# One routing stage in place of two, and 16 bit parts in the first attention's projections

## The chip, the core and the metric

One core of a Trainium2 chip. Its engines run side by side and meet at semaphores: TensorE (PE, with PEld for its weight loads), VectorE (DVE), ScalarE (ACT), GpSimd (POOL) and SyncE (SP, which starts transfers). The metric is the device time of one run in microseconds; less is better.

## What is computed

A model of two layers over x of 4 x 1024 rows of 256. Each half layer is `x = x + layernorm(f(layernorm(x)))`:

```python
x = x + ln(linear_attention(ln(x)))    # q, k, v = three 256x256 projections; k, q through elu + 1
x = x + ln(moe0(ln(x)))                # shared expert (512 wide) + 8 routed experts, top 2, sigmoid weights normalised
x = x + ln(softmax_attention(ln(x)))
x = x + ln(moe1(ln(x)))                # shared expert (384 wide) + 8 routed experts (192 wide), top 2 of a softmax
```

The router of each mixture gives 8 logits a row; the two best experts are taken with weights from the logits:

```python
topk_p, topk_idx = jax.lax.top_k(probs, TOP_K)
y = jnp.einsum('tei,ehi->teh', h, wd)
routed = jnp.einsum('te,teh->th', w, y)
```

## The kernel before

Rows are kept in tiles of 128, so x is 32 tiles (T) of 128 x 256, held on chip all the time. The program is a chain of stages. Each stage is one block: every engine has its own hand-written order of work, semaphores order the engines against each other, and all engines meet between two blocks. Products need nearly fp32 accuracy, so an operand is cut into a high and a low part, and three matmuls (high x high, low x high, high x low) add up in PSUM. Nearly everywhere the parts are fp16, and the weights are multiplied by `W_SCALE` = 64 before they are cut; only the first attention cuts into parts of 32 bits (F32R, which TensorE reads as rounded fp32).

**First attention** (`linear_attention`, block from about 2 to 150 us). The weights are cut by ScalarE (L798) and VectorE (L638). Then 32 slots run over the tiles. In slot i TensorE turns tile i + 2 by two transposes (L810), makes six matmuls of 512 columns for k and v (`project_kv`, L822) and sums k by v of the tile before (`sum_kv`, L843); in every second slot it makes the scores of two tiles (`score`, L858), and in two of four slots six matmuls of 512 columns for q of four tiles (`project_q`, L833). VectorE normalises (L647), makes the low part (L655), adds the bias (L665), maps k and q (L675, L683) and divides scores (L700 to L708); ScalarE makes the high part (L767), and the exp and relu of k and q (L773 to L782). GpSimd meanwhile makes masks and clears two `blank` tiles (L616), which SP sends to `x_rows`.

**Routing of a mixture** (`mixture`), two blocks. `router_logits` turns and cuts all 32 tiles, two at a time, makes logits in four rounds of eight tiles, and after each round VectorE does `keep` (L2316 or L2320), `maxima` (L2326) and `find` (L2332). Then `route` gives each row's two choices a slot in a list sorted by expert: GpSimd makes constants (L2099 to L2107); VectorE makes one-hot choices (L2134 to L2140), the weights of the choices (L2145 to L2159) from an exp of ScalarE (L2121); TensorE counts rows before a row and in a tile by two fp32 matmuls of 256 columns (L2115, L2116); VectorE then runs one instruction after the other, each waiting for the one before: scans over tiles (L2166), expert by expert, tiles of each expert (L2169 to L2174), slots (L2175 to L2184) and, last, the expert of each tile of the sorted list (L2186 to L2197).

**Shared expert** (`shared_expert`), the next block. TensorE starts on its own with `up` (L1814) for tile 0 and 1, from parts of x that the router left; it has two buffers of each result, so it needs the hidden low part of tile 0 (L1775) for its first `down`. VectorE normalises three tiles (L1760), and then in each slot one part of the routed weights (`cut_low`, L1785, after ScalarE's `cut_high`, L1737), `multiply` (L1768) and `hidden_low` (L1775). ScalarE copies normalised rows (`again`, L1722), loads its table for Silu (L1727), and does `silu`, `cut_high` and `hidden_high`. GpSimd adds slot tails (weights and row numbers, L1702) and writes each tile to `x_rows` at its slots by two indirect transfers (L1708). The routed experts follow in their own block and read `x_rows` and `expert_of`.

Of the kernel before, what the change touches and what calls it, by code (L numbers as in the profile page):

```python
# [4 lines left out]
F32 = mybir.dt.float32  # L5
# [487 lines left out]
def linear_attention(core, x_dram, w_dram, qkv_high, qkv_low, bias_q_col, bias_kv_row, zero_drams, coming):  # L493
# [10 lines left out]
    with Phase(nc, "la") as ph:  # L504
# [7 lines left out]
        xt_high = [ph.sb(f"xt_high{h}", [P, KD, G * P], F32R) for h in range(GROUPS_B)]  # L512
        xt_low = [ph.sb(f"xt_low{h}", [P, KD, G * P], F32R) for h in range(GROUPS_B)]
# [51 lines left out]
        with ph.block() as block:  # L565
# [61 lines left out]
            def _(dve):  # L627
# [23 lines left out]
                def low(i, w):  # L651

                    dve.wait_ge(s["high"], i + 1)
                    h, u = w // G % GROUPS_B, w % G
                    nc.vector.tensor_tensor(xt_low[h][:, :, u * P:(u + 1) * P],  # L655
                                            turn_ps[w % 2][:, 0:D].rearrange("p (k t) -> p k t", k=KD),
                                            xt_high[h][:, :, u * P:(u + 1) * P].bitcast(F32), ALU.subtract)\
                        .then_inc(s["low"], 1)

                def add_bias(i, j):  # L660
# [4 lines left out]
                    nc.vector.tensor_tensor(kv_lin[j][:, :, 0:P],  # L665
                                            kv_proj_ps[j][:, :].rearrange("p (k c) -> p k c", c=P),
                                            bias_kv[:, :].rearrange("p (k c) -> p k c", c=P), ALU.add)\
# [93 lines left out]
            def _(act):  # L761
# [15 lines left out]
                def parts_q(g, m):  # L777
                    act.wait_ge(s["q_projected"], g * KD + (m + 1))
                    ge(act, s["q_done"], g * KD + (m - 1))
                    nc.scalar.activation(q_exp[m][:, :], q_ps[:, :], ACT.Exp, bias=bias_q[:, m:m + 1])\  # L780
                        .then_inc(s["q_expd"], 1)
                    nc.scalar.activation(q_relu[m][:, :], q_ps[:, :], ACT.Relu, bias=bias_q[:, m:m + 1])\  # L782
# [13 lines left out]
                for k in range(KD):  # L796
                    act.wait_ge(w_in[k], 16)
                    nc.scalar.activation(qkv_high[:, k, :], given[:, k, :], ACT.Copy).then_inc(w_high_done, 1)  # L798
# [839 lines left out]

def shared_expert(core, name, w, x_rows, r, w_next, next_dram, filled):
# [11 lines left out]
    with Phase(nc, name) as ph:  # L1651
# [12 lines left out]
        next_high, next_low = ph.sem("next_high"), ph.sem("next_low")  # L1664

# [19 lines left out]
        with ph.block() as block:  # L1685
# [68 lines left out]
            def _(dve):  # L1754
# [34 lines left out]
                def slot(k, u):  # L1789
# [261 lines left out]
class Routing:  # L2051

    def __init__(self, ph):
        self.slots = ph.sb("slots", [P, T, 2], I32)
        self.tail = ph.sb("tail", [P, T, 2, ROW - D])
        self.row_of = self.tail[:, :, :, 0].bitcast(I32)
        self.weights = self.tail[:, :, :, 1]

        self.expert_of = ph.sb("expert_of", [P, SLOT_TILES // WORD], I32)


def route(core, name, r, normalise, top, index):

    nc = core.nc
    with Phase(nc, name) as ph:
        index_f = ph.sb("index_f", [P, T, 2])
        expert_iota = ph.sb("expert_iota", [P, E])
        tile_iota = ph.sb("tile_iota", [P, SLOT_TILES])  # L2070
        chosen = [ph.sb(f"chosen{c}", [P, T, E]) for c in range(2)]
        both = ph.sb("both", [P, T, E])
        before = ph.sb("before", [P, P])
        ones = ph.sb("ones", [P, P])
        total = ph.sb("total", [P, T, E])
        running = ph.sb("running", [P, T, E])
        count_i = ph.sb("count_i", [P, E], I32)
        n_tiles = ph.sb("n_tiles", [P, E])
        ends = ph.sb("ends", [P, E])
        starts = ph.sb("starts", [P, E])  # L2080
        slot = ph.sb("slot", [P, T, E])
        picked = ph.sb("picked", [P, T, E])
        slot_f = ph.sb("slot_f", [P, T, 2])
        passed = ph.sb("passed", [P, SLOT_TILES, E])
        expert_f = ph.sb("expert_f", [P, SLOT_TILES])
        packed = ph.sb("packed", [P, SLOT_TILES // 2])
        fours = ph.sb("fours", [P, SLOT_TILES // 4])
        shifted = ph.sb("shifted", [P, T, E])
        expd = ph.sb("expd", [P, T, E])
        denom = ph.sb("denom", [P, T, E])  # L2090
        sums = ph.sb("sums", [P, T])
        rank_ps, total_ps = ph.ps(), ph.ps()
        masks, counted = ph.sem("masks"), ph.sem("counted")
        chain, exp_ready, exp_done, both_done = ph.sem("chain"), ph.sem("exp_ready"), ph.sem("exp_done"), ph.sem("both")

        with ph.block() as block:  # L2096
            @block.gpsimd
            def _(pool):
                nc.gpsimd.memset(ones[:, :], 1.0).then_inc(masks, 1)  # L2099
                nc.gpsimd.memset(before[:, :], 1.0).then_inc(masks, 1)  # L2100
                nc.gpsimd.iota(expert_iota[:, :], pattern=[[1, E]], base=0, channel_multiplier=0,
# [347 lines left out]
```

## Time and profile before

| what | value |
|---|---|
| median of 3 runs | 1916.97 us (1915.84 to 1918.26) |
| profiled execution, its time | 1918.57 us |
| profiled execution, span of instructions | 1916.8 us (1.77 us lie around it) |
| TensorE busy | 1633.0 us (85%) |
| VectorE busy | 1435.4 us (75%) |
| ScalarE busy | 1094.9 us (57%) |
| GpSimd busy | 425.5 us (22%) |
| mean granted TensorE clock | 0.919 of 2.4 GHz |

Busy shares are means over stages that follow each other. A stage is read by itself: at which moments does TensorE stand still there, and what ends the wait. A timeline row gives start and duration in microseconds, engine, line, operation, result and operands, how many instructions are merged (x2), and in brackets the idle time before it with what ended it. Where instructions overlap in the engine, the distance between starts is what one costs, and it is less than its duration.

### The profile page before, as it was taken

What the parts mean: (1) busy time and instruction counts of PE and PEld (TensorE: products, weight loads), DVE (VectorE), ACT (ScalarE), POOL (GpSimd) and SP (SyncE); (2) the same over time, 40 slices, a digit from 0 to 9 for tenths busy, and PEclk for the clock granted to TensorE, in tenths of its full rate; (3) what the DMA queues carried; (4) which work ended last, traced back from release to release, by engine and by line L of the source; (5) the groups of instructions that cost most, each with busy time, mean ns of one, the idle gap of its engine ahead of it and who ended that gap; (6) DMA issues with size and microseconds to landing.
All of it is one profiled execution on the core that took longest, in us unless ns stands there. A gap on an engine that the chain in (4) does not pass through costs nothing. (4 is left out here: it accounts for less than half of the span.)

```text
span 1916.8 us, 42092 instructions
## 1 busy us (share of the span) xinstructions
PE 1633.0 (85%) x15122; PEld 940.0 (49%) x15122; DVE 1435.4 (75%) x2782; ACT 1094.9 (57%) x2216; POOL 425.5 (22%) x547
## 2 busy tenths in 40 slices
PE   6987569989999992768999999999997856999960
PEld 4765469956666661321222222222223646977750
DVE  6766877744444447959999999999991887756658
ACT  3335535523333333515999999999997453544423
POOL 2000246512222223220000000000000025844432
PEclk9998679999999996877999999999998977999985
DMA  8410035511111114421121121121002303444436
GB/s 329 177 36 7 1 114 167 164 58 60 59 59 57 62 37 157 127 90 45 34 63 45 39 63 40 45 57 44 19 13 93 131 1 92 140 124 129 129 120 206
DMA packets 113107, 164.47 MB, mean 86 GB/s; under 512 B 20294, under 2 KB 89804, under 8 KB 110604
## 3 DMA queue, kind: packets, MB, share of 16 engines
q1 hardware_dynamic: 97388, 117.85, 20.7%
q0 software_dynamic: 15520, 43.93, 6.1%
q8 instruction: 130, 2.13, 0.5%
q14 instruction: 69, 0.57, 0.1%
HBM read 89.07 MB, written 72.37 MB: 84 GB/s over the span
## 5 line engine op out<-in xcount | busy, mean ns | idle before, releaser
L1522 DVE TENSOR_REDUCE sa_row_max<-psum 128x1 f32<-128x1024 f32 x512 | 582.5, 1212 | 13.1 <-PE psum L1404 13.0
L1505 ACT ACTIVATE sa_probs<-psum 128x512 f32<-128x512 f32 x1024 | 549.6, 597 | 38.9 <-PE psum L1455 29.5
L1404 PE MATMUL psum<-v_k_max,v_q_stack 48*128 48x512 f16 x1024 | 301.9, 399 | 24.1 <-DVE sa_row_max L1522 16.2
L1435 PE MATMUL psum<-sa_probs,sa_v_now 128*32 128x256 f32 (+1 forms) x3840 | 321.5, 407 | 0.1
L1455 PE MATMUL psum<-v_q_stack,sa_k_main 49*128 49x512 f16 x1024 | 310.2, 385 | 2.4 <-ACT sa_probs L1505 1.4
L1999 PE MATMUL psum<-m0w_all,m0fx_xt_high 128*128 x568 | 193.4, 382 | 0.6 <-DVE m0fx_xt_low L1931 0.6
L1455 PEld LDWEIGHTS psum<-v_q_stack,sa_k_main 49*128 49x128 f16 x1024 | 64.6, 94 | 223.4 <-ACT sa_probs L1505 209.0
L1435 PEld LDWEIGHTS psum<-sa_probs,sa_v_now 128*32 128x32 f32 x3840 | 75.7, 108 | 190.3 <-issue 100.5
L1945 DVE TENSOR_TENSOR m0fx_ht_low<-psum,m0fx_ht_high 128x512 f16<-128x512 f32 x71 | 49.1, 692 | 134.4 <-ACT m0fx_ht_high L1913 134.4
L1328 POOL TENSOR_SCALAR sa_max_half<-sa_o_sb 128x128 f16<-128x128 f32 x32 | 9.3, 290 | 554.2 <-ACT sa_o_sb L1496 554.2
L1907 ACT ACTIVATE m0fx_gate<-psum 128x512 f32<-128x512 f32 x71 | 42.4, 597 | 152.7 <-PE psum L1999 152.7
L1890 POOL DMA_INDIRECT y_rows<-m0fx_y_sb,m0s_all x71 | 68.3, 961 | 274.0 <-DVE m0fx_y_sb L1952 274.0
L1999 PE MATMUL psum<-m0w_all,m0fx_xt_low 128*128 x284 | 108.5, 382 | 0.0
L1999 PE MATMUL psum<-m0w_all,m0fx_ht_high 128*128 x568 | 104.6, 273 | 0.2 <-DVE m0fx_ht_low L1945 0.2
L1814 PE MATMUL psum<-y,m0s_all 128*128 128x128 f16 x1536 | 93.3, 222 | 9.5 <-PEq L2096 9.5
L1814 PEld LDWEIGHTS psum<-y,m0s_all 128*128 128x128 f16 x1536 | 90.7, 99 | 10.9 <-issue 10.2
L1890 POOL DMA_INDIRECT y_rows<-m1fx_y_sb,m1fx_x_in x71 | 68.3, 962 | 94.4 <-DVE m1fx_y_sb L1952 94.4
L1999 PE MATMUL psum<-m1w_all,m1fx_xt_high 128*128 x284 | 82.4, 332 | 0.3 <-DVE m1fx_xt_low L1931 0.3
L1708 POOL DMA_INDIRECT x_rows<-m0fs_x_in,m_slots x64 | 72.9, 1139 | 42.4 <-ACT m0fs_x_in L1722 27.3
L1999 PEld LDWEIGHTS psum<-m0w_all,m0fx_xt_high 128*128 128x128 f16 x568 | 56.0, 99 | 53.2 <-issue 2.7
L1404 PEld LDWEIGHTS psum<-v_k_max,v_q_stack 48*128 48x128 f16 x1024 | 54.9, 94 | 54.8 <-DVE sa_row_max L1522 46.6
L1814 PE MATMUL psum<-y,m1s_all 128*128 128x128 f16 x1152 | 70.9, 221 | 9.4 <-PEq L2096 9.4
(355 smaller groups left out, 3377.5 us busy)
## 6 DMA issues: line engine op xcount, KB each, us to landing
x_rows<-la_blank SPq DMA_DIRECT2D x18, 1032.0 KB, 7.9
v_q_stack<-q_scratch SPq DMA_DIRECT2D x192, 64.0 KB, 2.4
m0s_all<-x_rows SPq DMA_DIRECT2D x71, 129.0 KB, 2.0
m1fx_x_in<-x_rows SPq DMA_DIRECT2D x71, 129.0 KB, 2.3
m0fs_stage<-in_up SPq DMA_DIRECT2D x16, 512.0 KB, 3.9
m0g_got<-y_rows SPq DMA_DIRECT2D x32, 256.0 KB, 3.8
o_scratch<-sa_o_sb POOLq DMA_DIRECT2D x32, 256.0 KB, 2.5
wo_o_in<-o_scratch SPq DMA_DIRECT2D x32, 256.0 KB, 3.6
```

Of the source, the lines that this page charges most:

```text
L1328: nc.gpsimd.tensor_scalar(max_half[n % 2][:, :], o_sb[n % 2][:, 0:P], 1.0 / MAX_SCALE, 1.0, ALU.mult, ALU.mult).then_inc(s["max_rounded"], 1)
L1404: nc.tensor.matmul(mx_ps[m % 2][:, half * 512:(half + 1) * 512], q_stack[h][side:side + ROWS, head, qt * P:(qt + 1) * P], k_max[side:side ...
L1435: last = nc.tensor.matmul(o_ps[32 * g:32 * g + 32, cols], v_now[:, kt, kv, :], probs[(GROUPS * step + g) % 16][:, cols], start=(kt == 0), ...
L1455: nc.tensor.matmul(st_ps[bank_of(at)][:, :], k_main[rows, kv, kt * P:(kt + 1) * P], q_stack[h][rows, kv * GROUPS + g, :], start=True, stop ...
L1505: nc.scalar.activation(probs[at % 16][:, :], st_ps[bank_of(at)][:, :], ACT.Exp, scale=0.25 / (QK_SCALE * QK_SCALE)).then_inc(s["expd"], 1)
L1522: nc.vector.tensor_reduce(row_max[n % 2][:, at % QT, column:column + 1], mx_ps[m % 2][:, :], AX.X, ALU.max).then_inc(s["maxed"], 1)
L1708: pool.indirect_dma_start(flat_rows, bass.IndirectOffsetOnAxis(ap=r.slots[:, i, c:c + 1], axis=0), x_in[i % HELD][:, c, :], None)\
L1814: last = nc.tensor.matmul(out, left(a, k), right(b, k), start=(m == 1), stop=(m == 3 * blocks))
L1890: pool.indirect_dma_start(y_rows, bass.IndirectOffsetOnAxis(ap=x_in[i % ROWS_HELD][:, D:D + 1].bitcast(I32), axis=0), y_sb[i % 2][:, :], N ...
L1907: nc.scalar.activation(gate[j][:, :], gate_ps[j][:, 0:F], ACT.Silu, scale=1.0 / W_SCALE)\
L1945: nc.vector.tensor_tensor(ht[j][1][0:ROWS, :, :], blocks(ht_ps[0:ROWS, 0:KF * P]), ht[j][0][0:ROWS, :, :], ALU.subtract).then_inc(s["ht_lo ...
L1999: last = nc.tensor.matmul(out, left(a, k), right(b, k), start=(m == 1), stop=(m == 3 * stop_at))
```

## The change

The projections' parts become fp16: `qkv_high`, `qkv_low`, `xt_high` and `xt_low`. The weights carry the factor 64, taken out when the results are read. No instruction of the first attention is added or removed. In the mixtures, `router_logits` and `route` become one block, `routing`. Its constants are made by GpSimd at the block's beginning. The one-hot choices of the first 24 tiles (`EARLY`) are made before the last `keep`, those of the last 8 after the last `find`; the count is made in two parts, from fp16 operands. One scan over all experts and tiles, with a factor that is 0 at each expert's first tile, takes the place of eight; the slots come out of fewer steps. The weights of the choices (`vector_weights`) move to the beginning of VectorE's part of `shared_expert`, before its first three normalisations, and the experts of the sorted tiles (`vector_experts`) behind those; GpSimd there waits for the weights.

```diff
 # linear_attention
-        xt_high = [ph.sb(f"xt_high{h}", [P, KD, G * P], F32R) for h in range(GROUPS_B)]
-        xt_low = [ph.sb(f"xt_low{h}", [P, KD, G * P], F32R) for h in range(GROUPS_B)]
+        xt_high = [ph.sb(f"xt_high{h}", [P, KD, G * P], F16) for h in range(GROUPS_B)]
+        xt_low = [ph.sb(f"xt_low{h}", [P, KD, G * P], F16) for h in range(GROUPS_B)]
...
-                    nc.vector.tensor_tensor(qkv_low[:, k, :], given[:, k, :], qkv_high[:, k, :].bitcast(F32),
-                                            ALU.subtract).then_inc(w_low_done, 1)
+                    nc.vector.scalar_tensor_tensor(out=qkv_low[:, k, :], in0=given[:, k, :], scalar=W_SCALE,
+                                                   in1=qkv_high[:, k, :], op0=ALU.mult, op1=ALU.subtract)\
...
-                    nc.vector.tensor_tensor(kv_lin[j][:, :, 0:P],
+                    nc.vector.scalar_tensor_tensor(out=kv_lin[j][:, :, 0:P],
...
+                                                   scalar=1.0 / W_SCALE,
...
 # shared_expert, GpSimd, then VectorE
+                pool.wait_ge(ending.weighted, 1)
                 for i in range(n):
...
+                ending.vector_weights(dve)
                 for i in range(3):
                     norm(i)
+                ending.vector_experts(dve)
                 slots(dve, slot)
...
 # RoutingEnd.vector_weights (normalise), each step waiting for the one before
+            nc.vector.tensor_scalar(self.denom[:, :, :], r.expd[:, :, 0:2], 1.0, None, ALU.add).then_inc(step, 1)
+            nc.vector.reciprocal(r.weights[:, :, :], self.denom[:, :, :]).then_inc(step, 1)
+            nc.vector.tensor_tensor(self.sums[:, :], r.weights[:, :, 0], r.weights[:, :, 1], ALU.add).then_inc(step, 1)
+            nc.vector.reciprocal(self.sums[:, :], self.sums[:, :]).then_inc(step, 1)
+        nc.vector.tensor_tensor(r.weights[:, :, :], given, self.sums[:, :].unsqueeze(2).to_broadcast([P, T, 2]),
...
 # RoutingEnd.vector_experts: the six steps of L2186 to L2197, unchanged
...
 # routing, GpSimd, behind its two instructions for shift
+                nc.gpsimd.memset(all_ones[:, :], 1.0).then_inc(s["masks"], 1)
+                nc.gpsimd.memset(before[:, :], -1.0).then_inc(s["masks"], 1)
+                nc.gpsimd.memset(going_on[:, :, :], 1.0).then_inc(s["masks"], 1)
+                nc.gpsimd.iota(expert_iota[:, :], pattern=[[1, E]], base=0, channel_multiplier=0,
+                nc.gpsimd.iota(r.tile_starts[:, :], pattern=[[P, SLOT_TILES]], base=0, channel_multiplier=0,
+                nc.gpsimd.iota(r.row_of, pattern=[[P, T], [B * N, 2]], base=0, channel_multiplier=1)\
...
+                nc.gpsimd.memset(going_on[:, :, 0:1], 0.0).then_inc(s["masks"], 1)
+                nc.gpsimd.affine_select(out=before[:, :], in_=before[:, :], compare_op=ALU.is_ge, fill=0.0, base=0,
...
 # routing, TensorE, behind the logits
+                for n, (first, last) in enumerate(((0, EARLY), (EARLY, T))):
+                    pe.wait_ge(s["both_done"], n + 1)
+                    nc.tensor.matmul(rank[:, :, first:last], before[:, :], both[:, :, first:last], start=True, stop=True)
+                    nc.tensor.matmul(total[:, :, first:last], all_ones[:, :], both[:, :, first:last], start=True,
...
 # routing, VectorE (choose: a cast of the indices, two compares, one addition)
+                choose(0, 0, EARLY)
                 keep(NG // ROUND - 1)
                 maxima(NG // ROUND - 1)
                 find(NG // ROUND - 1)
+                choose(1, EARLY, T)
+                if not r.normalise:
+                    nc.vector.tensor_tensor(shifted[:, :, :], top[:, :, :], top[:, :, 0:1].to_broadcast([P, T, E]),
...
+                then(nc.vector.tensor_tensor_scan(running[:, :, :].rearrange("p e t -> p (e t)"),
...
+                then(nc.vector.tensor_scalar(needed[:, :], running[:, :, T - 1], (P - 1) / 2, TO_TILES, ALU.add, ALU.add))
+                then(nc.vector.tensor_scalar(needed[:, :], needed[:, :], TO_TILES, None, ALU.subtract))
+                then(nc.vector.tensor_tensor_scan(r.ends[:, :], all_ones[:, 0:E], needed[:, :], 0.0, ALU.mult, ALU.add))
+                then(nc.vector.tensor_tensor(starts[:, :], r.ends[:, :], needed[:, :], ALU.subtract))
+                then(nc.vector.tensor_tensor(slot[:, :, :], rank, running[:, :, :], ALU.add))
+                then(nc.vector.tensor_tensor(slot[:, :, :], slot[:, :, :],
+                                             starts[:, :].unsqueeze(2).to_broadcast([P, E, T]), ALU.add))
+                for c in range(2):
+                    last = nc.vector.tensor_tensor(picked[:, c, :, :], chosen[:, c, :, :],
+                                                   slot[:, :, :].rearrange("p e t -> p t e"), ALU.mult)
+                then(last)
+                then(nc.vector.tensor_reduce(slot_f[:, :, :].rearrange("p c t -> p (c t)"),
...
+                then(nc.vector.tensor_copy(r.slots[:, :, :], slot_f[:, :, :].rearrange("p c t -> p t c")))
```

## Rows read from the trace of the kernel before

**Rows 1.** Timeline of VectorE (start us, us) round the first mixture's routing.

```profile
240.71 0.20 DVE L2316 SCALAR_TENSOR_TENSOR m0rl_logits<-psum,m0rl_bias 128x64 f32<-128x64 f32 x1
...
242.65 0.16 DVE L2332 FIND_INDEX8 m0l_index<-m0l_top,m0rl_logits 128x8 uint32<-128x8 f32 x1
244.59 0.20 DVE L2134 CAST m0r_index_f<-m0l_index 128x64 f32<-128x64 uint32 x1 [1.78 <-POOL m0r_before L2107]
244.82 0.76 DVE L2136 TENSOR_TENSOR m0r_chosen<-m0r_expert_iota,m0r_index_f 128x256 f32<-128x256 f32 x2
...
246.73 0.20 DVE L2147 TENSOR_SCALAR m0r_denom<-m0r_expd 128x64 f32<-128x64 f32 x1 [0.48 <-ACT m0r_expd L2121]
...
248.19 0.23 DVE L2151 TENSOR_TENSOR m_tail<-m_tail,m0r_sums 128x64 f32<-128x64 f32 x1
...
248.91 1.10 DVE L2166 TENSOR_TENSOR_SCAN m0r_running<-m0r_ones,m0r_total 128x32 f32<-128x32 f32 x8
...
250.66 0.18 DVE L2173 TENSOR_TENSOR_SCAN m0r_ends<-m0r_ones,m0r_n_tiles 128x8 f32<-128x8 f32 x1
...
254.48 0.20 DVE L2184 CAST m_slots<-m0r_slot_f 128x64 int32<-128x64 f32 x1
...
255.50 0.75 DVE L2188 TENSOR_REDUCE m0r_expert_f<-m0r_passed 128x72 f32<-128x576 f32 x1
...
256.97 0.17 DVE L2197 SCALAR_TENSOR_TENSOR m_expert_of<-m0r_fours 128x9 int32<-128x9 f32 x1
257.73 1.38 DVE L1760 TENSOR_SCALAR m0fs_x_in<-x,mean_var,rstd 128x256 f32<-128x256 f32 x4 [0.59 <-PEq L2096]
262.40 1.23 DVE L1785 SCALAR_TENSOR_TENSOR m0w_all<-m0fs_stage,m0w_all 128x1024 f16<-128x1024 f32 x1 [3.29 <-ACT m0w_all L1737]
```

**Rows 2.** Timeline of TensorE, same stretch: the shared expert's first matmuls and first `down`.

```profile
257.73 7.97 PE L1814 MATMUL psum<-y,m0s_all 128*128 128x128 f16 x96 [9.49 <-PEq L2096]
265.71 0.28 PE L1814 MATMUL psum<-m0s_all,m0fs_ht_high 128*128 128x256 f16 x1
```

**Rows 3.** Timeline of ScalarE, start of the first shared expert.

```profile
258.94 1.28 ACT L1727 ACT_TABLE_LOAD   x1
...
261.31 1.06 ACT L1737 ACTIVATE m0w_all<-m0fs_stage 128x1024 f16<-128x1024 f32 x1 [0.23 <-DMA m0fs_stage<-in_up]
```

**Rows 4.** Timeline of VectorE, second mixture: routing weights begin, first `cut_low`.

```profile
1586.92 0.42 DVE L2157 TENSOR_REDUCE m1r_sums<-m1r_expd 128x32 f32<-128x256 f32 x1 [0.48 <-ACT m1r_expd L2121]
...
1587.76 0.23 DVE L2159 TENSOR_TENSOR m_tail<-m1r_expd,m1r_sums 128x64 f32<-128x64 f32 x1
...
1601.75 0.56 DVE L1785 SCALAR_TENSOR_TENSOR m1w_all<-m1fs_stage,m1w_all 128x384 f16<-128x384 f32 x1 [2.69 <-ACT m1w_all L1737]
```

**Rows 5.** Timeline of TensorE in the second mixture: first `down` of the shared expert.

```profile
1603.98 0.28 PE L1814 MATMUL psum<-m1s_all,m1fs_ht_high 128*128 128x256 f16 x1 [0.60 <-DVE m1fs_ht_low L1775]
```

**Rows 6.** Timeline, first attention: one `project_kv` and the matmul behind it.

```profile
99.06 0.48 PE L822 MATMUL psum<-w_qkv_high,la_xt_high 128*128 128x512 f32 x1
...
100.53 0.61 PE L843 MATMUL psum<-la_kv_lin,la_k_map 128*128 128x129 f32 x4
```

**Rows 7.** Timeline of TensorE in the second attention's projections, which use 16 bit parts.

```profile
760.96 0.20 PE L1119 MATMUL psum<-m0g_weights_high,m0g_xt_high 128*128 128x64 f16 x1
...
765.98 0.39 PE L1110 MATMUL psum<-m0g_xt_high,m0g_weights_high 128*128 128x512 f16 x1
...
767.07 0.38 PE L1110 MATMUL psum<-m0g_xt_low,m0g_weights_high 128*128 128x512 f16 x1
```

**Rows 8.** Waits of TensorE from 13 to 150 us: total us, times, longest.

```profile
PE psum L843 <- DVE la_k_map L675: 7.4, 7, 1.9
PE psum L810 <- DVE la_xhat L647: 5.5, 6, 2.5
```

**Rows 9.** Timeline of VectorE, one normalisation beside GpSimd's clearing of `blank`.

```profile
18.81 3.00 DVE L647 TENSOR_SCALAR la_xhat<-x,mean_var,rstd 128x256 f32<-128x256 f32 x1
```

**Rows 10.** Timeline of GpSimd, the same moment.

```profile
18.08 3.57 POOL L616 MEMSET la_blank<- 128x2064 f32 x2
```

More of the change, by code:

```diff
@@ L1636, in vector_low, with __init__ @@
             .then_inc(self.low_done, 1)
+class Routing:
+    def __init__(self, ph, normalise):
+        self.normalise = normalise
+        self.slots = ph.sb("slots", [P, T, 2], I32)
+        self.tail = ph.sb("tail", [P, T, 2, ROW - D])
+        self.row_of = self.tail[:, :, :, 0].bitcast(I32)
+        self.weights = self.tail[:, :, :, 1]
+        self.expert_of = ph.sb("expert_of", [P, SLOT_TILES // WORD], I32)
+        self.expd = ph.sb("expd", [P, T, E])
+        self.ends = ph.sb("ends", [P, E])
+        self.tile_starts = ph.sb("tile_starts", [P, SLOT_TILES])
@@ L2209, in router_logits @@
     AHEAD = 2
+    EARLY = T - ROUND * G
+    TO_TILES = 1.5 * 2.0 ** 23 * P
     xt = core.xt
     with Phase(nc, name) as ph:
+        top = ph.sb("top", [P, T, 8])
+        index = ph.sb("index", [P, T, 8], mybir.dt.uint32)
+        expert_iota = ph.sb("expert_iota", [P, E])
+        chosen = ph.sb("chosen", [P, 2, T, E])
+        both = ph.sb("both", [P, E, T], F16)
+        index_f = ph.sb("index_f", [P, T, 2])
+        all_ones = ph.sb("all_ones", [P, P], F16)
+        before = ph.sb("before", [P, P], F16)
+        going_on = ph.sb("going_on", [P, E, T])
+        running = ph.sb("running", [P, E, T])
+        needed = ph.sb("needed", [P, E])
+        starts = ph.sb("starts", [P, E])
+        slot = ph.sb("slot", [P, E, T])
+        picked = ph.sb("picked", [P, 2, T, E])
+        slot_f = ph.sb("slot_f", [P, 2, T])
+        shifted = ph.sb("shifted", [P, T, E])
         bias = ph.sb("bias", [P, E])
@@ L2217, in router_logits @@
         logit_ps = [ph.ps() for j in range(2)]
-        s = {n: ph.sem(n) for n in ("bias_in", "shifted", "xhat_done", "xhat_second", "turned", "high", "low", "logged", "kept", "maxed", "found")}
+        rank_ps, total_ps = ph.ps(), ph.ps()
+        rank, total = (ps[:, 0:E * T].rearrange("p (e t) -> p e t", e=E) for ps in (rank_ps, total_ps))
+        s = {n: ph.sem(n) for n in ("bias_in", "shifted", "xhat_done", "xhat_second", "turned", "high", "low", "logged", "kept", "maxed", "found",
+                                    "masks", "indexed", "matched", "both_done", "counted", "exp_ready", "expd", "slotted")}
         def turned(j):
@@ L2290, in _ @@
                     nc.scalar.activation(part(g, 0), turned(g % BANKS), ACT.Copy).then_inc(s["high"], 1)
+                if r.normalise:
+                    act.wait_ge(s["maxed"], NG // ROUND)
+                    nc.scalar.activation(r.expd[:, :, :], top[:, :, :], ACT.Exp, scale=-1.0).then_inc(s["expd"], 1)
+                else:
+                    act.wait_ge(s["exp_ready"], 1)
+                    nc.scalar.activation(r.expd[:, :, :], shifted[:, :, :], ACT.Exp).then_inc(s["expd"], 1)
             @block.vector
@@ L2349, in mixture @@
+                then(nc.vector.tensor_copy(r.slots[:, :, :], slot_f[:, :, :].rearrange("p c t -> p t c")))
 def mixture(core, nc, name, F, shared, normalise, bias_row, up_r, down_r, x_rows, y_rows, filled):
     with Phase(nc, name) as ph:
-        r = Routing(ph)
+        r = Routing(ph, normalise)
         with Phase(nc, name + "w") as pw:
             w = Weights(pw, E, F)
-            with Phase(nc, name + "l") as pl:
-                top = pl.sb("top", [P, T, 8])
-                index = pl.sb("index", [P, T, 8], mybir.dt.uint32)
-                router_logits(core, name + "rl", shared.router, bias_row, top, index)
-                route(core, name + "r", r, normalise, top, index)
+            routing(core, name + "r", shared.router, bias_row, r)
```

231 lines of the change are left out of this document (92 added, 139 removed).

## The prediction

> **What bounds the kernel now.** I read the page's busy shares first, then the windows and timelines of the stages that the edits touch. The page's chain of waits that ended last goes back only over the last stage, so it says nothing on these. The stages follow each other with a meeting of all engines between them: what a stage loses is paid in full, and what one saves is kept only if no later stage waits for something else. Two places matter.
>
> *Between the last logit and the shared expert* one engine works at a time. VectorE ends the last `find` at 242.81, waits 1.78 us for GpSimd's constants, and runs its chain until 257.14; the meeting costs 0.59 more, and the shared expert begins at 257.73 [rows 1]. TensorE does nothing in the 9.49 us before its first matmul there [rows 2]. Nothing covers this chain: 257.73 - 242.81 = 14.92 us are on the path, and what is cut from them comes off the time.
>
> *In the first attention* TensorE is busy most of the time, but not alone on the path. It waits 7.4 us for mapped k and 5.5 us for normalised tiles [rows 8], and in both cases the work that it waits for hangs on its own projections two steps earlier. So its saving counts in part.
>
> **Routing, removed and added.** I price the new chain of the first mixture from the old rows. Two compares of 256 elements take 0.76 us, so 0.34 for one behind another and 0.42 for the last; with the hand-over of 0.03 to 0.04 us that the row of the cast shows (0.20 long, next start after 0.23) a step of 256 costs 0.46. An instruction of 8 elements costs 0.18 + 0.03 = 0.21 and a reduction of 576 elements 0.75 [rows 1].
>
> - Choices of 24 tiles, ahead of the last `keep`: cast 0.23, two compares of 192 elements 0.62, addition 0.30: 1.15 us. `keep` began at 240.71 without idle time before it [rows 1], so this is paid in full.
> - Choices of 8 tiles behind the last `find`: cast 0.21, compares of 64 elements 0.39, addition 0.22: 0.82.
> - Count: two fp16 matmuls of 64 columns, of the kind that takes 0.20 us [rows 7], and two hand-overs between engines: 0.5 (bounds 0.3 to 0.7).
> - One scan of 256 elements. The trace has none so long. From 8 elements (0.18) it would be 0.18 + 248 x 0.0012 = 0.48, if I take the slope from the duration of 0.21 that a scan of 32 has in the row of eight (1.10 us, of which seven distances of 0.127). If those distances are mostly elements it is about 0.70. I take 0.70; bounds 0.45 and 1.1 (eight scans as before).
> - Four steps of 8 elements, 0.84; two of 256, 0.92; two products 0.80; a reduction of 512 elements 0.72; the cast 0.23: 3.51.
> - The meeting, 0.59.
>
> The sum is 1.15 + 0.82 + 0.5 + 0.70 + 3.51 + 0.59 = 7.27 in place of 14.92: 7.65 us saved. New operands with a stride, such as `both` written across and `slot` read across, could cost more: doubling the addition and the products would take back 1.4. The second mixture runs the same code with one more subtraction of 256 elements, which falls into the count's 0.5; I take 7.5 there.
>
> On the scan there is a rule. The Trainium skill (DVE: opcode table, instruction layouts, handler registers and perf-mode slots, section 6) says that the built-in scan runs at half throughput. No row here shows a long scan; the distance of 0.127 us between scans of 32 agrees with it better than their duration does. With it the chain is the 7.27 us of my sum, without it 7.05.
>
> **What the shared expert gives back.** The moved steps are the weights, 246.73 to 248.42 and a hand-over, 1.72 us, and the experts, 254.71 (the cast before them at 254.48 with its hand-over) to 257.14, 2.43 us [rows 1]. VectorE would begin at the stage's start S with weights to S + 1.7, normalise to S + 2.8, do the experts to S + 5.2 and the fourth normalisation to S + 5.6. Before, it sat idle 3.29 us until `cut_low` at 262.40, which is S + 4.67 [rows 1], behind ScalarE's `cut_high` at S + 3.58, which itself waited for a transfer [rows 3]. ScalarE's copies and, behind them, its table load at S + 1.21 move by 1.7, to S + 2.9 [rows 3]; then come the table (1.28), `silu`, and `cut_high` at S + 4.75, done at S + 5.8. So `cut_low` starts at S + 5.83, 1.15 late. TensorE's 96 matmuls end at S + 7.97 and its first `down` followed at once [rows 2]: it will wait 1.15 us, and since it has no slack behind that, this stays. GpSimd's first transfer moves by 1.7 too, but its pace of two transfers a tile is shorter than TensorE's work on a tile; no cost.
>
> In the second mixture the weights are 1586.92 to 1587.99, 1.07 us, with the hand-over [rows 4]; S is 1597.68 (the idle 2.69 before 1601.75, less 1.38 of normalising). VectorE is done at S + 1.07 + 1.04 + 2.43 + 0.35 = S + 4.89, against `cut_low` at S + 4.07: 0.82 late. TensorE already waited 0.60 there for `hidden_low` [rows 5], so all 0.82 is paid.
>
> **Projections.** A group of six matmuls of 512 columns takes 100.53 - 99.06 = 1.47 us in 32 bit parts [rows 6]. In 16 bit parts five distances take 767.07 - 765.98 = 1.09, and a sixth 0.22: 1.31 [rows 7]. That is 0.16 a group, and 32 groups for k and v and 16 for q make 7.7 us of TensorE. The other engines' edits change the arithmetic of an instruction, not its count or size, and each stays one pass over the same elements: nothing either way. How much of 7.7 counts? In four slots TensorE makes six groups. Two of them (k and v in the third and fourth slot) lie beside a run from ScalarE's maps over VectorE's normalisation to mapped k, on which TensorE then waits [rows 8]; four count: 0.64 for four tiles, 5.1 for 32. Less the beginning and the boundaries between batches, where VectorE is late, I take 4.5, with bounds of 0 (VectorE takes over wholly) and 7.7.
>
> **GpSimd's constants.** They now run at the router's beginning, beside VectorE's first normalisations. A normalisation beside a clearing of `blank` took 3.00 us, and ended with GpSimd's 3.57 us [rows 9, 10]. The constants are smaller; blocking them all out would be at most some 1.3 us a mixture (they made VectorE wait 1.78 before, with the meeting in it [rows 1]). VectorE then waits for ScalarE's first high part anyway, so I take 0.2 each; bounds 0 and 1.3.
>
> **The sum.** 7.65 + 7.5 - 1.15 - 0.82 + 4.5 - 0.4 = 17.3 us. The profiled execution of 1918.57 us becomes 1901.3 (its span of 1916.8 becomes 1899.5); it lies 1.6 above the median of the runs, so the median, 1916.97, becomes 1899.7.
>
> **Rivals.**
> - *The projections were hidden.* If VectorE and ScalarE set every slot, the 4.5 is 0: 1904.2. For it: the waits of rows 8. Against it: these waits are short beside the stage's 137 us.
> - *All of the moved work is paid* in the shared expert, 1.72 + 2.43 and 1.07 + 2.43 in place of 1.97: 5.7 us more, 1905.4. For it: VectorE is in order, and TensorE has no slack. Against it: 3.29 us of idle time in rows 1.
> - *GpSimd blocks VectorE* for all of its constants: 2 x 1.1 us more than I took, 1901.9. For it: rows 9 and 10. Here the Trainium skill speaks against the change (SBUF — State Buffer, section Who interferes with whom): the two engines share a pair of ports, locked for a whole instruction, and a scalar form of VectorE may need it. Rows 9 and 10 agree.
> - *TensorE is the path in every slot*: 7.7 in place of 4.5, 1896.5.
> - *Slower: TensorE's clock.* If shorter groups leave TensorE idle more often and its granted clock falls from 2.4 to 1.2 GHz, a group of 1.31 us becomes some 2.6. Of the 48 groups, 14 at the low clock would eat the whole 17.3 us; half of the groups would make it 1931, and all of them 1962. Against it: the fp16 projections of rows 7 run at the high clock (0.22 us for 512 columns) right after waits.
> - *The change does not do what it says*, because something else holds the shared expert back: 1917. The 9.49 us of rows 2 exclude it nearly.
>
> **How the numbers follow.** Forecast 0.63; projections hidden 0.13; all moved work paid 0.07; GpSimd 0.05; TensorE everywhere 0.05; clock 0.03; no effect 0.04. The time is 1899.7 us. The range goes from 1894 (all of 7.7 and a scan and hand-overs at their low bounds) to 1907 (the worst of the hidden cases, with strides at double). About 0.2% of this kernel, 3.8 us, is what a measurement can tell from no change; only the last two cases come near it: faster 0.93, same 0.04, slower 0.03.
>
> **What would show it.** Right: the shared expert begins about 7.3 us after the last `find` would have ended before; TensorE waits about 1.1 us before its first `down` in the first mixture; groups in the first attention take 1.31 us and the attention ends 4 to 5 us earlier. Wrong: the scan or the crosswise additions above 1 us; a normalisation at the router's start longer than 1 us; more stretches of half clock between 13 and 150 us; waits of TensorE for mapped k that grow by as much as its groups shrink.

## The result

The changed kernel takes 1906.64 us (median of 4 runs, 1904.44 to 1908.79) against 1916.40 beside it: 0.9948 of the time, 95% interval 0.9931 to 0.9965, which is 10.0 us less (6.7 to 13.2). Run once more later it took 1905.59 against 1917.28, 0.9930 (0.9916 to 0.9945): 13.4 us less by that ratio, 11.7 by the medians. I had forecast 1899.7, 17.3 us less, with a range from 1894 to 1907.

The stretch of a stage below runs from its first TensorE instruction to that of the next. Windows of the kernel before, then of the changed one, one profiled execution each (start and end, us, busy time of PE, PEld, DVE, ACT and POOL, then the granted clock, the DMA share and GB/s):

```profile
219.10:257.69 38.59, 21.06 (x324) 18.08 (x324) 33.25 (x170) 16.24 (x32) 1.13 (x6) 0.63 0.01 2
257.69:392.79 135.10, 130.63 (x1920) 125.63 (x1920) 93.88 (x160) 72.75 (x129) 79.65 (x96) 0.98 0.53 160
...
1480.35:1559.03 78.68, 53.41 (x401) 41.98 (x401) 65.67 (x185) 34.74 (x67) 16.12 (x14) 0.89 0.28 92
1559.03:1597.65 38.62, 21.69 (x324) 19.46 (x325) 32.85 (x168) 16.39 (x32) 1.12 (x6) 0.59 0.00 1
1597.65:1700.17 102.52, 97.80 (x1440) 93.87 (x1440) 69.75 (x160) 55.06 (x129) 76.54 (x96) 0.98 0.44 133
```

```profile
11.96:147.48 135.52, 112.82 (x608) 71.15 (x608) 99.19 (x275) 51.67 (x128) 13.00 (x26) 0.94 0.44 172
...
216.95:248.77 31.82, 18.79 (x324) 16.15 (x324) 28.96 (x150) 16.14 (x32) 1.68 (x8) 0.71 0.01 2
248.77:384.71 135.94, 130.99 (x1921) 125.99 (x1921) 97.57 (x171) 72.59 (x129) 82.50 (x96) 0.98 0.53 159
...
739.52:838.03 98.51, 69.49 (x424) 29.99 (x424) 75.66 (x224) 49.37 (x94) 18.53 (x27) 0.79 0.40 121
...
1472.96:1553.28 80.32, 54.70 (x400) 42.18 (x401) 66.36 (x185) 35.17 (x68) 16.84 (x19) 0.88 0.26 90
1553.28:1585.91 32.63, 20.64 (x324) 18.62 (x324) 29.37 (x151) 16.00 (x31) 0.71 (x4) 0.60 0.01 2
1585.91:1689.42 103.51, 97.87 (x1440) 93.95 (x1440) 73.07 (x169) 54.94 (x129) 76.60 (x96) 0.98 0.45 132
```

The same stretches, in us, from the windows of one profiled execution of each kernel:

| stretch | before | changed | again | projections alone | routing alone | all three amendments |
|---|---|---|---|---|---|---|
| first attention | 139.36 | 135.52 | 138.48 | 135.44 | 136.02 | 134.64 |
| routing, mixture 1 | 38.59 | 31.82 | 32.15 | 38.60 | 32.15 | 31.21 |
| shared expert 1 | 135.10 | 135.94 | 136.03 | 135.41 | 135.93 | 135.04 |
| first gathering | 96.88 | 98.51 | 96.19 | 98.35 | 95.90 | 95.46 |
| second residual | 78.68 | 80.32 | 80.55 | 78.89 | 79.05 | 79.64 |
| routing, mixture 2 | 38.62 | 32.63 | 32.30 | 38.37 | 32.03 | 32.10 |
| shared expert 2 | 102.52 | 103.51 | 103.45 | 102.50 | 103.38 | 103.66 |

The routing stretches win 6.8 and 6.0 us, the shared experts give back 0.84 and 0.99. The shared experts are stable: 135.90 to 136.06 and 103.38 to 103.51 us in all eight profiles that leave their code as the change made it. The routing stretches scatter more, 31.82 to 32.87 and 32.03 to 33.41 us with the same routing code; the longest of the second, 33.40 and 33.41, have the lowest granted clock, 0.50. So the two gains hold to about 1 us. The first attention holds to less: one program took 135.52 and 138.48 there, so the 3.84 us that it seems to win can't be read from a pair of profiles.

VectorE's chain in the first mixture (timeline; it answers to [rows 1]):

```profile
238.41 0.19 DVE L2326 CAST m0r_index_f<-m0r_index 128x48 f32<-128x48 uint32 x1
...
239.30 0.99 DVE L2334 TENSOR_TENSOR m0r_both<-m0r_chosen 128x192 f16<-128x192 f32 x1
239.92 0.42 DVE L2297 SCALAR_TENSOR_TENSOR m0r_logits<-psum,m0r_bias 128x64 f32<-128x64 f32 x1
...
242.27 0.17 DVE L2326 CAST m0r_index_f<-m0r_index 128x16 f32<-128x16 uint32 x1
...
242.88 0.44 DVE L2334 TENSOR_TENSOR m0r_both<-m0r_chosen 128x64 f16<-128x64 f32 x1
243.70 0.69 DVE L2354 TENSOR_TENSOR_SCAN m0r_running<-m0r_going_on,psum 128x256 f32<-128x256 f32 x1 [0.38 <-PE psum L2246]
...
246.16 1.10 DVE L2365 TENSOR_TENSOR m0r_picked<-m0r_chosen,m0r_slot 128x256 f32<-128x256 f32 x2
247.29 0.69 DVE L2368 TENSOR_REDUCE m0r_slot_f<-m0r_picked 128x64 f32<-128x512 f32 x1
248.01 0.20 DVE L2370 CAST m_slots<-m0r_slot_f 128x64 int32<-128x64 f32 x1
248.80 0.20 DVE L1677 TENSOR_SCALAR m0fs_denom<-m_expd 128x64 f32<-128x64 f32 x1 [0.59 <-PEq L2182]
```

The scan is 0.69, as priced. The crosswise 16 bit addition (it writes across the order in which its result is kept) of 192 elements is 0.99, where two compares of as many take 0.63, and `keep` behind it takes 0.42 in place of 0.20. The early choices are 1.51 us, the late ones with the count 1.43, the rest from the scan's start 5.10 with the meeting: with 0.22 for `keep`, 8.26 in place of 14.92.

TensorE's first `down` in the two shared experts (timeline):

```profile
257.73 0.28 PE L1899 MATMUL psum<-m0s_all,m0fs_ht_high 128*128 128x256 f16 x1 [0.61 <-DVE m0fs_ht_low L1858]
...
1593.17 0.28 PE L1899 MATMUL psum<-m1s_all,m1fs_ht_high 128*128 128x256 f16 x1 [1.45 <-DVE m1fs_ht_low L1858]
```

A wait of 0.61 stands where there was none [rows 2], and 0.60 has become 1.45 [rows 5]. What stands ahead of VectorE's first `cut_low`, in the first and in the second mixture (timelines of ScalarE and VectorE):

```profile
253.38 1.05 ACT L1820 ACTIVATE m0w_all<-m0fs_stage 128x1024 f16<-128x1024 f32 x1
253.90 0.41 DVE L1843 TENSOR_SCALAR m0fs_x_in<-x,mean_var,rstd 128x256 f32<-128x256 f32 x1
254.46 1.23 DVE L1868 SCALAR_TENSOR_TENSOR m0w_all<-m0fs_stage,m0w_all 128x1024 f16<-128x1024 f32 x1
...
1589.81 0.52 ACT L1820 ACTIVATE m1w_all<-m1fs_stage 128x384 f16<-128x384 f32 x1
1590.41 0.62 DVE L1843 TENSOR_SCALAR m1fs_x_in<-x,mean_var,rstd 128x256 f32<-128x256 f32 x1
1590.95 0.54 DVE L1868 SCALAR_TENSOR_TENSOR m1w_all<-m1fs_stage,m1w_all 128x384 f16<-128x384 f32 x1
```

In the first mixture two rows are late together: ScalarE's `cut_high` ends at 254.43, and VectorE's fourth normalisation, behind the six expert steps, at 254.31. In the second, `cut_high` ends at 1590.33 and `cut_low` follows VectorE's normalisation at once: there VectorE's row alone is late.

The second router's start (timeline; before, then changed):

```profile
1558.24 1.38 DVE L2298 TENSOR_SCALAR m1rl_xhat<-x,mean_var,rstd 128x256 f32<-128x256 f32 x4 [3.19 <-PEq L272]
```

```profile
1552.00 1.87 DVE L2279 TENSOR_SCALAR m1r_xhat<-x,mean_var,rstd 128x256 f32<-128x256 f32 x4 [3.18 <-PEq L272]
...
1552.77 0.31 POOL L2197 MEMSET m1r_going_on<- 128x256 f32 x1
```

The four normalisations took 1.38 before and take 1.87 now; GpSimd's constants run beside them. The delay comes ahead of the router's first transposes, with which the window of the second residual stage ends: from the first normalisation to them it is 1559.03 - 1558.24 = 0.79 us before and 1553.28 - 1552.00 = 1.28 now. So 0.5 of the 1.6 us that the second residual stage seems to lose are the constants'.

A group of six in the first attention (timeline; answers to [rows 6]):

```profile
91.56 0.38 PE L827 MATMUL psum<-w_qkv_high,la_xt_high 128*128 128x512 f16 x1
...
92.86 0.61 PE L848 MATMUL psum<-la_kv_lin,la_k_map 128*128 128x129 f32 x4
```

1.30 us in place of 1.47, as priced.

### The profile page after: what moved, and what is told of

It is laid out like the page before. It is cut to its first block and busy times, and to the rows that moved or that the text cites. A ratio compares the mean times of both kernels' runs of the same rounds, so it can differ in the third digit from the quotient of the medians.

```text
span 1907.1 us, 42049 instructions
## 1 busy us (share of the span) xinstructions
PE 1627.4 (85%) x15122; PEld 913.5 (48%) x15122; DVE 1435.0 (75%) x2765; ACT 1093.8 (57%) x2216; POOL 429.7 (23%) x551
## 5 line engine op out<-in xcount | busy, mean ns | idle before, releaser
L1527 DVE TENSOR_REDUCE sa_row_max<-psum 128x1 f32<-128x1024 f32 x512 | 582.5, 1216 | 12.2 <-PE psum L1409 12.1
L2084 PE MATMUL psum<-m0w_all,m0fx_ht_low 128*128 x284 | 77.4, 273 | 0.0
```

Source lines behind the costliest of these rows:

```text
L1527: nc.vector.tensor_reduce(row_max[n % 2][:, at % QT, column:column + 1], mx_ps[m % 2][:, :], AX.X, ALU.max).then_inc(s["maxed"], 1)
L2084: last = nc.tensor.matmul(out, left(a, k), right(b, k), start=(m == 1), stop=(m == 3 * stop_at))
```

## The experiments

My theory: the two parts add; the chain is longer than priced because of strides; the shared expert gives back through ScalarE's late copies and table load; the projections count for less than 4.5 us; the losses further on are clock, not change. The rivals stand in the expectations.

**Each part alone.** The kernel before with the 16 bit projections; the changed kernel with the 32 bit ones.

> The kernel before with the 16 bit projections alone. If the two parts of the change act separately, the first attention's stretch (first transposes to the first ones of the next stage) shrinks from 139.4 to about 135.5 us, the first transposes start 0.4 to 0.8 us later as in the changed kernel, and the time falls by 2 to 3 us, to 1913.5 to 1915. If the other engines hold the attention and its shrinking came from elsewhere, the stretch stays near 139 and the time at 1916.5. If my priced 4.5 us arrive whole: 1912.

> The changed kernel with the 32 bit projections put back, so the routing alone. If the parts act separately: router and routing 31.8 and 32.6 us in place of 38.6 and 38.6, the shared experts 0.8 to 1.0 us longer each, 10.9 us less up to there, and a time of 1906 to 1909, depending on what the stages behind give back. If the later stages' losses (1.6 us each in the first gathering and the second residual stage) belong to the routing edits, they are there again; if they come from where the stages lie against the stretches of half clock, they are of another size here.

Projections alone: 0.9992 (0.9982 to 1.0002), 1.5 us less (3.5 less to 0.4 more). Routing alone: 0.9937 (0.9923 to 0.9950), 12.1 us less (9.6 to 14.8). Routing carries nearly all of it, with 1904.87 us a little below the 1906 to 1909 that I expected. The sum, 13.6 us, lies within the interval of the repetition, so the two parts can add; the time with the projections alone, 1916.10, does not tell their 2 us from nothing. The first gathering took 98.35 us with the projections alone and 95.90 with the routing alone, so its 1.6 us need not be the routing's.

**The attention, distance by distance.** No stretch of half clock fell between 11 and 118 us in the run with the routing alone (32 bit) and in the one by experts below (16 bit). From the first tile's high part to the last one's they took 118.53 - 11.70 = 106.83 and 116.34 - 11.59 = 104.75 us: 2.1 us is what the 16 bit parts are worth at equal clock, in one execution of each. The starts of ScalarE's `k_exp`, one a tile, show where (timeline; 32 bit, then 16 bit):

```profile
62.60 0.42 ACT L773 ACTIVATE la_k_exp<-la_kv_lin 128x256 f32<-128x256 f32 x1 [1.41 <-DVE la_kv_lin L665]
...
65.44 0.42 ACT L773 ACTIVATE la_k_exp<-la_kv_lin 128x256 f32<-128x256 f32 x1 [1.74 <-DVE la_kv_lin L665]
...
69.01 0.42 ACT L773 ACTIVATE la_k_exp<-la_kv_lin 128x256 f32<-128x256 f32 x1 [1.41 <-DVE la_kv_lin L665]
...
71.85 0.42 ACT L773 ACTIVATE la_k_exp<-la_kv_lin 128x256 f32<-128x256 f32 x1 [1.85 <-DVE la_kv_lin L665]
...
76.64 0.42 ACT L773 ACTIVATE la_k_exp<-la_kv_lin 128x256 f32<-128x256 f32 x1 [1.41 <-DVE la_kv_lin L665]
```

```profile
61.64 0.42 ACT L776 ACTIVATE la_k_exp<-la_kv_lin 128x256 f32<-128x256 f32 x1 [1.41 <-DVE la_kv_lin L666]
...
64.18 0.42 ACT L776 ACTIVATE la_k_exp<-la_kv_lin 128x256 f32<-128x256 f32 x1 [1.54 <-DVE la_kv_lin L666]
...
67.75 0.42 ACT L776 ACTIVATE la_k_exp<-la_kv_lin 128x256 f32<-128x256 f32 x1 [1.41 <-DVE la_kv_lin L666]
...
70.60 0.42 ACT L776 ACTIVATE la_k_exp<-la_kv_lin 128x256 f32<-128x256 f32 x1 [1.86 <-DVE la_kv_lin L666]
...
75.29 0.42 ACT L776 ACTIVATE la_k_exp<-la_kv_lin 128x256 f32<-128x256 f32 x1 [1.41 <-DVE la_kv_lin L666]
```

2.84, 3.57, 2.84 and 4.79 us became 2.54, 3.57, 2.85 and 4.69. Two distances don't move at all.

**Fewer matmuls, and another order on ScalarE.**

```
...
for xt, wt in ((xt_high, qkv_high), (xt_low, qkv_high)):   # and the same for the queries
...
```

> The changed kernel, its projections made of four matmuls in place of six: the products with the low part of the weights are left out, so the output is less exact. TensorE has 0.43 us less in each of 48 groups, 20.7 us in all. In full clock four tiles of the first attention take 12.39, 13.65 or 15.19 us in 16 bit parts, and 0.36 us more in 32 bit parts, where TensorE's groups differ by 0.96 in all. If the same share (0.36 of 0.96) of every cut counts: 12.39 becomes 11.4, the stretch some 7.5 us shorter. If four of six groups count, as I forecast: 12.39 becomes 10.7, 13 us shorter. If the other engines have taken over by now: 12.39 stays above 12.1, less than 2.5 us shorter.

The distances became 2.53, 3.56, 2.85 and 4.26: the first has reached a floor of the other engines, the next two stay, only the last falls, by the whole 0.43 of one group. The four tiles that took 12.39 us take 12.18: the last of the three expectations. The stretch was 132.99 us, with a granted clock of 0.91 in place of 0.94; one time was taken, 1899.77 us.

The order on ScalarE, with the next tile's high part ahead of the first half of the queries:

```
...
                    if real(i + 2):
                        high(i + 2, w + 2)
                    if w % G == 1 and real(g * G):
                        parts_q(g, 0)
...
```

> The changed kernel with one exchange on ScalarE in the first attention: the next tile's high part ahead of the exponential and the relu of the first half of the queries, which wait for TensorE's first query group. If that group stands on the path because ScalarE's high part, VectorE's low part and bias stand behind it: four tiles take about 11.4 in place of 12.39 us, the stretch 128 in place of 135.5, the time about 1899. If the loss only moves (to ScalarE's maps of k behind the queries' parts, or to VectorE): 12.0 or more, less than 3 us.

> The same exchange with the 32 bit projections put back. If the first query group is what made 0.36 us of four tiles count, the difference between 32 and 16 bit parts falls below 0.2 us in four tiles, 1 us in the stretch. If TensorE becomes the bound once the exchange is made, it rises to 0.6 or more, 5 us in the stretch, and the 16 bit parts are then worth what I forecast.

The distances became 3.39, 3.57, 2.84 and 3.98: 0.71 less in the last, 0.85 more in the first. The loss only moved, as the rival says, but not to where it looked, the maps of k: within the first distance ScalarE's next high part waits for TensorE's transposes, which stand behind the second query group (timeline of ScalarE).

```profile
63.42 0.38 ACT L770 ACTIVATE la_xt_high<-psum 128x256 f16<-128x256 f32 x1 [0.65 <-PE psum L815]
```

In 32 bit parts they are 3.55, 3.57, 2.85 and 4.16: 0.34 us more in four tiles, not under 0.2. My idea that the first query group alone makes the difference falls. The times, 1903.32 (0.9923, 0.9900 to 0.9947) and 1907.28 (0.9944, 0.9925 to 0.9964), don't tell them apart.

What holds the changed kernel's distances was read from the timelines of the run with the routing alone (32 bit) and of the one by experts (16 bit), and not isolated further: ahead of one `k_exp` TensorE does the second query group and the group of k and v in a row, and VectorE's bias addition waits for both; ahead of another the first query group holds ScalarE. The bias addition in 32 bit and in 16 bit parts (timelines of these two runs, one fence each):

```profile
108.40 0.69 DVE L665 TENSOR_TENSOR la_kv_lin<-psum,la_bias_kv 128x512 f32<-128x512 f32 x1 [0.22 <-PE psum L822]
```

```profile
106.30 0.69 DVE L666 SCALAR_TENSOR_TENSOR la_kv_lin<-psum,la_bias_kv 128x512 f32<-128x512 f32 x1
```

The wait of 0.22 is gone.

**Strides.** Choices and products kept in the order of experts; the reduction reads crosswise in their place.

```
chosen = ph.sb("chosen", [P, 2, E, T])      # was [P, 2, T, E]; picked likewise
...
nc.vector.tensor_tensor(both[:, :, first:last], chosen[:, 0, :, first:last], chosen[:, 1, :, first:last], ALU.add)
```

> The changed kernel with the choices and the products kept in the order of experts, so that the addition writes and the products read without a stride, and the closing reduction reads crosswise instead. If strides make up what the chain took beyond my price: the additions fall from 0.99 and 0.44 to about 0.33 and 0.20 us, the two products from 1.10 to about 0.80, and each router stretch by about 1.0 us; time about 1904.6. If a crosswise reading in the reduction costs as much as the write did, the reduction grows from 0.69 to about 1.2 and only 0.5 us a mixture are left: 1905.6. If the additions stay at 0.99, it was the 16 bit output and not the stride: 1906.2.

Timeline of VectorE, first mixture:

```profile
237.38 0.36 DVE L2334 TENSOR_TENSOR m0r_both<-m0r_chosen 128x192 f16<-128x192 f32 x1
237.82 0.23 DVE L2297 SCALAR_TENSOR_TENSOR m0r_logits<-psum,m0r_bias 128x64 f32<-128x64 f32 x1
...
243.65 0.76 DVE L2365 TENSOR_TENSOR m0r_picked<-m0r_chosen,m0r_slot 128x256 f32<-128x256 f32 x2
244.45 1.01 DVE L2368 TENSOR_REDUCE m0r_slot_f<-m0r_picked 128x64 f32<-128x512 f32 x1
```

The addition falls to 0.36 with the same 16 bit output, so the stride it was, and `keep` recovers with it. The pair of products wins 0.34, the reduction loses 0.32. 0.6 us of the chain are left, between the two expectations. Time 1903.14 (0.9930, 0.9915 to 0.9945). This interval and those of the next runs, down to the early table, overlap with the changed kernel's: their readings rest on the rows and stretches, not on the times.

**GpSimd's constants.** `pool.wait_ge(s["xhat_done"], 4)` ahead of them.

> The changed kernel with GpSimd's eight constants held back until VectorE has made its first four normalisations (VectorE then waits for ScalarE's first high part). If the constants block a normalisation: in the second mixture the four normalisations go from 1.87 back to 1.38 us and the first low part starts 0.5 us earlier; in the first mixture they go to 1.44 or less (1.44 to 1.97 in the runs so far). If the delay has another source, 1.87 stays. In the time at most 1 us: not told apart.

The second router's start, timeline:

```profile
1547.50 1.38 DVE L2280 TENSOR_SCALAR m1r_xhat<-x,mean_var,rstd 128x256 f32<-128x256 f32 x4 [3.17 <-PEq L272]
```

1.38, and the first transposes follow 0.79 us after the first normalisation, as before the change: in the second mixture the constants did block. In the first mixture it is 1.44, which the changed kernel showed with the constants in place, so this run says nothing there. One time was taken, 1902.74.

**The give-back.** First the normalisations ahead of the weights, with one expert step behind each of six tiles:

> The changed kernel with the moved steps in another order in the shared expert: three normalisations, then the weights, and the six expert steps one behind each of the first six tiles. If the give-back comes from the order on VectorE and ScalarE ahead of the first tile: the first wait of TensorE for the low part goes from 0.61 back to about 0 in the first mixture and below 0.6 in the second, the two stretches return from 135.9 and 103.5 to 135.1 and 102.5, and the time is about 1904.8. If the moved work is paid wherever it stands (VectorE without slack in the tiles), the stretches stay at 135.9 and 103.5 and the time at 1906.6.

Timeline, first shared expert:

```profile
258.75 0.59 DVE L1839 TENSOR_SCALAR m0fs_x_in<-x,mean_var,rstd 128x256 f32<-128x256 f32 x1 [1.81 <-DMA x_rows<-m0fs_x_in,m_slots]
...
262.56 0.28 PE L1897 MATMUL psum<-m0s_all,m0fs_ht_high 128*128 128x256 f16 x1 [2.07 <-DVE m0fs_ht_low L1854]
```

The first wait went, but one of the four buffers was still being sent when VectorE wanted it, and `cut_low` and the product stood behind that normalisation. The weights came 1.0 us later than in the changed kernel and the rows' first transfer 0.8 (S + 3.7 in place of S + 2.9); whether this alone makes the wait of 1.81 isn't shown. The stretch grew to 138.99 us, a part of it from the clock, whose granted share fell to 0.50 right behind that wait (263.6 to 267.0 us). In the second mixture, with eight buffers, the stretch fell to 102.97. Both expectations missed this. Time 1905.10 (0.9934, 0.9920 to 0.9947).

Then the weights first again, the six expert steps still one behind each of six tiles, and the table loaded beside the weights:

```
nc.scalar.activation(early[:, :], core.rstd[:, 0:1], ACT.Silu)   # ahead of again(0), again(1)
```

> The changed kernel with the weights first, as it has them, but ScalarE's table load for silu ahead of its copies, beside the weights, and the six expert steps one behind each of the first six tiles. If the give-back is ScalarE's row of copies, table load, silu and cut behind the late normalisations: TensorE's first wait for the low part falls from 0.61 us to about 0, the two stretches go from 135.9 and 103.5 to 135.1 and 102.5, and the time falls by about 1.8 us. If the rows' transfers, which the weights delay, hold VectorE at a later tile (as in the run with the normalisations first, 1.81 us), the wait comes back there and the stretches stay.

Timeline, first shared expert:

```profile
248.76 1.28 ACT L1829 ACT_TABLE_LOAD   x1 [7.29 <-PEq L2182]
...
252.39 1.06 ACT L1817 ACTIVATE m0w_all<-m0fs_stage 128x1024 f16<-128x1024 f32 x1 [0.23 <-DMA m0fs_stage<-in_up]
...
256.89 0.27 PE L1899 MATMUL psum<-m0s_all,m0fs_ht_high 128*128 128x256 f16 x1
```

`cut_high` stands at S + 3.6 as before the change, the first `down` follows without a wait, and the stretches are 135.21 and 102.12: the give-back is gone. This run doesn't say which of its two moves did it, since the expert steps are out of VectorE's row and the table out of ScalarE's. By the rows of the result, as an estimate, the early table alone could win some 0.1 us in the first mixture before VectorE's row holds `cut_low`, and nothing in the second; it was not run alone. Time 1902.80 (0.9921, 0.9906 to 0.9935).

**The changed kernel again, and all three amendments.**

> The changed kernel once more, unaltered, for a second profile and for the time beside the next two on one chip. If the 1.6 us that the first gathering and the second residual stage seemed to lose belong to the change, they are 98.5 and 80.3 us again. If they only fall where a stretch of half clock comes to lie in one execution, they come out otherwise (95.5 to 98 and 78.7 to 80.3 in the runs so far), and the two stretches of half clock within the first attention's full batches, 1.4 to 1.7 us each, may be missing too. Time 1904 to 1907.

> The changed kernel with the choices in the order of experts, the constants held back, and the shared expert as in the run before this one. If the three act separately: router stretches about 31.2 and 31.4 us (from 31.8 to 32.1 and 32.6), shared experts 135.1 and 102.5, some 3 us in all: 1901 to 1903. If the half-clock stretches take it back, no less than the changed kernel beside it.

The first gathering came out at 96.19, not 98.51: its loss isn't the change's. The second residual stage stayed at 80.55. The 0.5 us of the constants are in it (1.28 us from the first normalisation to the first transposes, again). The rest follows the clock: without these starts, 0.79 or 1.28 us, the stage takes 77.9 us before and 77.8 in the run with the routing alone, both with a granted clock of 0.89, and 79.0 and 79.3 in the two executions of the changed kernel, with 0.88. In the first of them the clock was at its half from 1532 to 1534 us, where the run with the routing alone has no such stretch. Why one falls there in one execution and not in another stays open.

All three amendments together: 1899.33 us, 0.9901 (0.9888 to 0.9914), against 0.9930 (0.9916 to 0.9945) of the changed kernel on the same chip; the intervals just don't meet. The first routing stretch (31.21) and the first shared expert (135.04) came out as expected. The second routing stretch did not (32.10, not 31.4), nor did the second shared expert (103.66): there ScalarE's first `cut_high` waited 1.63 us for its transfer, which had not been late in the run before. The stretches account for some 1.9 of the 6.3 us between the two medians (0.94, 0.20, 0.99, less 0.21), and the constants for 0.5 in the second residual stage's window; for the rest the first attention (134.64, after 138.48) and the first gathering stand out, and these vary between executions of one program.

## Why the forecast was too large

The sign and the main source held, and so did the range, with 0.4 us to spare: its upper end of 1907 was set for hidden projections and strides at double, and the runs came part of the way to both. The size was 10.0 us and, repeated, 11.7 to 13.4, in place of 17.3. Term by term:

- *Routing, 7.65 and 7.5:* it was 14.92 - 8.26 = 6.7 in the first mixture; the second's stretch lost 6.0, and 6.3 when run again. Scan, count and small steps came as priced. The failed step is the price of `both` and `slot`: I named the strides, kept "doubling" for the range, and left them out of the sum. The early choices with `keep` took 1.51 + 0.22 = 1.73 us in place of 1.15, and the two products 247.29 - 246.16 = 1.13 in place of 0.80: 0.9 of the 1.0 us by which the chain's 8.26 passed the priced 7.27. The addition's duration trebled against its price (0.99 against 0.30).
- *The scan:* 0.69 in both mixtures, against my 0.70. In the changed kernel's trace a scan takes 0.17 for 8 elements and 0.69 for 256, an addition 0.17 and 0.42: an element more costs twice as much. The half throughput of the Trainium skill (DVE: opcode table, instruction layouts, handler registers and perf-mode slots, section 6) agrees with that.
- *Give-back, 1.15 and 0.82:* 0.84 and 0.99. The mechanism fits the rows: `cut_low` started at S + 5.66, where I had S + 5.83, and in the second mixture at S + 5.01, where I had S + 4.89 from VectorE's row. The wait itself was 0.61 and not 1.1, since the 96 matmuls ahead of it took longer, too (8.32 us in place of 7.97); the first `down` came at S + 8.93 in place of S + 7.98. That the later row transfers cost nothing was right for the change: with the first of them 0.8 us later still, one wait for the four buffers came, and the stretch was 3 us longer with the clock behind it.
- *Constants, 0.2 each:* 0.5 in the second mixture (1.87 in the changed kernel and when run again, against 1.38), paid in the window of the stage ahead; 0 to 0.5 in the first (1.44 to 1.97 over the runs). This is the rival of GpSimd in small. The Trainium skill's rule of the shared ports (SBUF — State Buffer, section Who interferes with whom) agrees with the second mixture; in the first the profiled execution of the changed kernel shows 1.44, no delay at all.
- *Projections, 4.5:* this is the largest single miss. The group was priced rightly (1.30 us), but "four count" was counted from waits. In full clock 0.36 to 0.40 of 0.96 us in four tiles count, and nothing or 0.1 at the beginning and where two batches meet: 2.1 us in the stretch. The distances of 3.57 and 2.85 don't change with TensorE's work at all, and of the four groups that I took as counting a little over two did. The measured 2.1 lies midway between my forecast and the rival "the projections were hidden", and the time alone (1.5 us, 3.5 less to 0.4 more) can't exclude it.
- *Clock:* the attention's granted clock is 0.94 in both profiles, and 0.93 when run again. The rival of a falling clock did not come.

The terms as measured, 6.7 + 6.3 - 0.84 - 0.99 + 2.1 - 0.5 = 12.8, lie within both intervals (6.7 to 13.2, and 10.5 to 16.1 when repeated). The first profile lost 1.6 us in each of two later stages: the first gathering's are scatter between executions; of the second residual stage's, 0.5 are the constants in this sum, and the rest goes with its clock.

## What to carry to other kernels

Before a saving on a busy engine is counted, write down the distances between one marker per tile and see which of them contain that engine's work; waits alone overcount. Where an operand is written or read crosswise, put a price for it into the sum; here the crosswise 16 bit write took nearly three times the straight one, the crosswise 32 bit reads 1.4 to 1.5 times. Where steps are moved behind a meeting, list each engine's first instructions there up to the first one that needs both: if two rows end together, as here, relieving one of them wins little. And look where a window ends before a loss in it is put down to its stage: the constants' delay stood in the stage ahead.

## What the hardware showed

- VectorE's addition with a crosswise 16 bit output took 0.99 us for 192 elements against 0.36 straight; crosswise reading in 32 bits cost less: 0.59 against 0.42 for one product of 256, and 1.01 against 0.69 for a reduction of 512.
- A group of six matmuls of 512 columns took 1.47 us on 32 bit parts and 1.30 on 16 bit parts, both at the full granted clock: the smaller format saves 12% of TensorE's time here.
- One program's first attention took 135.52 and 138.48 us in two executions; where a half-clock stretch fell into it, four tiles took 0.9 to 1.7 us longer than in a run without.
